# Waiting for direct and for indirect context transfers apart, in the first stage of a perceiver layer

## What was changed

The function that waits for both kinds of transfer now takes the chunk number: at chunk 0 it waits for the direct transfers, at chunk 2 (SURE) for the indirect ones, and it is called inside the loops over chunks, of the scores and of the readout.

```diff
--- before.py
+++ after.py
@@ -310,9 +310,12 @@
                             bass.IndirectOffsetOnAxis(ap=ctx_row[:, part, n:n + 1], axis=0),
                             bounds_check=2 * BC * P - 1, oob_is_err=False).then_inc(ld_kept[part][j % 2], 16)
 
-            def wait_chunks(pe, j, part):
-                pe.wait_ge(ld_sure[part][j % 2], 16 * SURE * HB * (j // 2 + 1))
-                pe.wait_ge(ld_kept[part][j % 2], 16 * (FEW - SURE) * HB * (j // 2 + 1))
+            def wait_chunks(pe, j, part, c):
+
+                if c == 0:
+                    pe.wait_ge(ld_sure[part][j % 2], 16 * SURE * HB * (j // 2 + 1))
+                if c == SURE:
+                    pe.wait_ge(ld_kept[part][j % 2], 16 * (FEW - SURE) * HB * (j // 2 + 1))
 
             def load_further(sp, counts, j):
                 with further(sp, counts, j):
@@ -565,8 +568,8 @@
 
                         if j >= 2:
                             pe.wait_ge(exp_ready, j - 1)
-                        wait_chunks(pe, j, 0)
                         for c in range(FEW):
+                            wait_chunks(pe, j, 0, c)
                             for k in range(KD):
                                 for half in range(HB):
                                     b = HB * j + half
@@ -623,7 +626,7 @@
                                 pe.wait_ge(ld_w, 16)
                             values(pe, j - 2, 3)
                         pe.wait_ge(pT_copied, j + 1)
-                        wait_chunks(pe, j, 1)
+                        wait_chunks(pe, j, 1, 0)
                         for half in range(HB):
                             sum_chunk(j, half, probT[:, j % 2, 0], cbuf[j % 2][:, half, 0, D:2 * D], True, False)
                         with further(pe, counts, j):
@@ -634,6 +637,7 @@
                                 ins.then_inc(r_pv[j], 1)
                             pe.wait_ge(r_pv[j], HB)
                         for c in range(1, FEW):
+                            wait_chunks(pe, j, 1, c)
                             for half in range(HB):
                                 ins = sum_chunk(j, half, probT[:, j % 2, c], cbuf[j % 2][:, half, c, D:2 * D],
                                                 False, c == FEW - 1)
```

## The computation

```python
def _L0_xattn_ref(hidden_states, memory_tokens, memory_mask):
    scale = 1.0 / jnp.sqrt(jnp.asarray(D, hidden_states.dtype))
    scores = jnp.einsum('bsd,bmd->bsm', hidden_states, memory_tokens) * scale
    scores = jnp.where(memory_mask[:, None, :], scores, neg_inf)
    attn = jax.nn.softmax(scores, axis=-1)
    readout = jnp.einsum('bsm,bmd->bsd', attn, memory_tokens)
    ...
x = x + _L0_xattn_ref(_layernorm(x), ctx_2048, mask_BxS2_bk0)
x = x + _L0_attn_ref(_layernorm(x), w_qkv, w_out)
x = x + _L0_ffn_ref(_layernorm(x), ...)
```

## Baseline

| what | value |
| --- | --- |
| time, median of 3 runs | 400.48 us |
| the profiled execution: time, span | 399.79 us, 398.1 us |
| granted TensorE clock, mean | 0.986 |
| TensorE matmul busy | 353.0 us (89%) |
| VectorE, ScalarE, GpSimd busy | 226.4, 183.7, 176.2 us |
| chain that ended last | PE 33%, DMA 17%, issue 5%, DVE 3%, POOL 2% |
| of it: gathers of the expert loop | 12% |
| direct transfers of context, issue to landing | 3.8 us |
| indirect transfers into `cbuf`, issue to landing | 3.3 / 3.7 / 5.4 us (min / median / max) |

### Profiler output for the unedited kernel

The page is one execution under the profiler, slowest core; times in us unless marked ns, Lnnn a source line. Parts: engine busy times, 40 slices in busy tenths (PEclk is TensorE's granted clock), DMA queues, the critical chain, the costliest instruction groups (busy, mean ns, idle before and its releaser), DMA issues.

```text
span 398.1 us, 8574 instructions
## 1 busy us (share of the span) xinstructions
PE 353.0 (89%) x2884; PEld 267.6 (67%) x2885; DVE 226.4 (57%) x618; ACT 183.7 (46%) x364; POOL 176.2 (44%) x191
## 2 busy tenths in 40 slices
PE   2358896989998999899899999999999999999966
PEld 2356462334547565699799988887878779999522
DVE  3601332222558465688588988764445457764675
ACT  9313054121534317355356655555556556679200
POOL 0777750040000001356466766556757656775300
PEclk9999998999999999899899999999999999999999
DMA  7897656079961931169889999999989972326994
GB/s 234 272 328 245 200 184 244 20 216 423 417 199 24 410 126 39 56 207 322 276 300 336 334 340 314 324 320 332 341 294 326 314 285 82 86 79 185 342 399 180
DMA packets 34992, 99.05 MB, mean 249 GB/s; under 512 B 9449, under 2 KB 9577, under 8 KB 34810
## 3 DMA queue, kind: packets, MB, share of 16 engines
q1 hardware_dynamic: 21978, 77.47, 55.0%
q0 software_dynamic: 12960, 20.89, 16.2%
HBM read 97.61 MB, written 17.01 MB: 288 GB/s over the span
## 4 chain that ended last, share of the span: by engine, by line
PE 33%; DMA 17%; issue 5%; DVE 3%; POOL 2%; ACT 1%; POOLq 0%; DVEq 0%
PE bank L1203 19%; DMA gathered<-tokens,idx 12%; PE bank L1210 6%; PE bank L1182 4%; DMA rows<-eo,idx 3%; DMA places<-rows 2%; PE bank L1156 1%; DVE dn_lo L1513 1%; PE bank L1626 1%; POOL rows L1172 1%; POOL gathered L1167 1%; PE bank L1597 1%; DVE hid L1503 0%; ACT sil L1576 0%; DVE hid_hi L1506 0%
## 5 line engine op out<-in xcount | busy, mean ns | idle before, releaser
L1203 PE MATMUL bank<-slotT,places 128*128 128x112 f32 x1008 | 127.6, 281 | 0.0
L1167 POOL DMA_INDIRECT gathered<-tokens,idx x65 | 65.2, 1003 | 127.0 <-DVE idx L1163 100.4
L1203 PEld LDWEIGHTS bank<-slotT,places 128*128 128x128 f32 x1008 | 120.0, 195 | 0.0
L1172 POOL DMA_INDIRECT rows<-eo,idx x65 | 71.1, 1094 | 26.7 <-issue 17.9
L1503 DVE TENSOR_TENSOR hid<-sil,bank 128x112 f32<-128x112 f32 x65 | 17.6, 271 | 60.8 <-ACT sil L1576 58.7
L1581 ACT ACTIVATE eo<-bank 112x512 f32<-112x512 f32 x65 | 38.9, 598 | 28.0 <-PE bank L1210 28.0
L1182 PEld LDWEIGHTS bank<-ident,gathered 112*128 112x128 f32 x260 | 29.1, 142 | 23.4 <-DMA gathered<-tokens,idx 16.1
L1182 PE MATMUL bank<-ident,gathered 112*128 112x112 f32 x260 | 37.2, 266 | 7.3 <-DMA gathered<-tokens,idx 6.3
L1513 DVE TENSOR_TENSOR dn_lo<-places,dn_hi 128x512 fp32r<-128x512 f32 x63 | 43.1, 685 | 0.0
L1576 ACT ACTIVATE sil<-bank 128x112 f32<-128x112 f32 x65 | 17.2, 264 | 51.7 <-PE bank L1203 51.7
L1586 ACT ACTIVATE slotT<-bank 128x448 f32<-128x448 f32 x65 | 35.1, 540 | 11.1 <-PE bank L1182 10.7
(11 more groups left out here) (235 smaller groups left out, 487.8 us busy)
## 6 DMA issues: line engine op xcount, KB each, us to landing
places<-in_w_expert SPq DMA_DIRECT2D x63, 768.0 KB, 7.7
places<-rows SPq DMA_DIRECT2D x7, 1024.0 KB, 9.8
cbuf<-in_ctx_both SPq DMA_DIRECT2D x16, 256.0 KB
places<-in_ctx_both SPq DMA_DIRECT2D x16, 256.0 KB, 3.8
places<-in_w_qkv SPq DMA_DIRECT2D x1, 2048.0 KB, 8.3
last<-in_w_expert SPq DMA_DIRECT2D x2, 768.0 KB, 12.7
gathered<-tokens,idx POOLq DMA_INDIRECT x65, 6.7
rows<-eo,idx POOLq DMA_INDIRECT x65, 7.2
```

The costliest lines, as they stand in the source:

```text
L1167: return nc.gpsimd.indirect_dma_start(gathered[0:slots, b], None, tokens, bass.IndirectOffsetOnAxis(ap=idx[0:slots, u, 0:1], axis=0), boun ...
L1172: return nc.gpsimd.indirect_dma_start(rows, bass.IndirectOffsetOnAxis(ap=idx[0:slots, u, 1:2], axis=0), eo[0:slots, b], None, bounds_check ...
L1203: ins = nc.tensor.matmul(bank[:, 2 + b, half * SL:(half + 1) * SL], gate_w(w, half, k), slotT[:, b, k], start=(k == 0), stop=(k == KD - 1))
```

## On the chip

Run time went down by 0.53%.

With the change the kernel takes 396.84 us (median of 20 runs, 392.77 to 399.99), and the kernel before, in 20 runs beside it, 399.48 us (394.96 to 404.10). The ratio is 0.9947, with a 95% interval of 0.9923 to 0.9971: faster by some 2.1 us of 399.48, at least 1.2 and at most 3.1. The ratios here set aside runs that lie far above the fastest of their own kernel, so they need not be the quotients of the medians.

A forecast was written before the change was run, and what follows sets the result against it. The prediction took the first scores' wait for their last indirect transfer, passed on through SyncE's direct loads to the last scores, as the bound. Sum: 400.5 - 2.0 = 398.5 us, 8 times in 10 between 397.2 and 400.4.

The forecast's parts named there:

- the first scores were held by an indirect transfer alone: First stage, TensorE: first scores begin at 22.02 us after 4.41 us idle, released by their last indirect transfer.
- The estimate of their start without it, near 20.0 us: First scores: TensorE still reads four counts into registers, about 0.6 us per read, so it is ready near 20.0 us.
- The direct transfers, put at about 17.0 us: First scores' direct chunks: issued by 13.24 us, landing some 3.8 us later, about 17.0.
- they would then end 2.0 us earlier: First scores: chunks 0 and 1 run 3.36 us from 20.0, ending about 2.0 us before 27.49.
- the gain reaches the end of the stage through SyncE: First stage: SyncE holds its second set until the first scores end; its direct loads release the last scores at 50.19 us.
- TensorE's own chain would move along by as much: First stage up to the last scores: TensorE's chain has only short gaps, so it too moves by about 2 us.
- the gap ahead of the second scores might be an indirect transfer in truth: Second scores: if their 2.39 us gap is really an indirect transfer, the split covers it as well.
- the split of the readouts brings nothing: Readouts: they wait for ScalarE, not for transfers, so splitting their waits brings nothing.
- the expert loop's gathers might fall worse and cost more than is gained: Expert loop: gathers, 12% of the chain, fall some 3.5 us worse against weight loads, giving 402 us; chance of slower 0.07.

## Afterwards

### Why the prediction was right, and where a step missed

The main cause of the measured gain is that the first tile's scores no longer wait for their last indirect transfer. They start at 19.55 us instead of 22.02, 2.47 us earlier. With this one wait split and all others joint the kernel took 396.86 us, a ratio of 0.9965 (0.9932 to 0.9998) to the kernel before; the whole change has 0.9947 (0.9923 to 0.9971). With all waits split but this one it took 400.03 us, a ratio of 1.0057 (1.0017 to 1.0096).

- That the first scores were held by an indirect transfer alone, while everything else was there: right. The estimate of their start without it, near 20.0 us, was 0.45 us too late. The direct transfers, put at about 17.0 us, came later than that: with 18 transposes added ahead, where TensorE was ready sooner, one of them released the first scores at 18.73 us. In the change they held nothing up.
- That they would then end 2.0 us earlier: this step missed as a fixed length. The prediction moved the 3.36 us of the first two chunks as they stood. In two traces of the change, however, three of the four chunks took 1.95 to 1.98 us, where before only the first did, and the scores ended at 26.32 and 26.27, which is 1.17 and 1.22 us earlier than 27.49. With only the first scores split they ran at full speed from the same start and ended at 23.51, 3.98 us earlier; in two kernels with the whole change and SyncE held behind these scores they ended at 25.29 and 24.92, 2.20 and 2.57 us earlier. So 2.0 lies inside what the traces show, and no one length stands for it. That the slow length is TensorE's low clock is inferred and not shown: it is the length of products at a recorded 0.50, but in the first trace of the change the record says 1.00 there.
- That the gain reaches the end of the stage through SyncE, which waits for these scores before it loads on: SyncE can be the link, but that it alone hands the gain on isn't shown. Wherever a direct transfer released the last scores without a hold, they started a fixed time behind the end of the first: 50.19 - 27.49 = 22.70 us before, 48.98 - 26.32 = 22.66 with the change, 50.94 - 28.37 = 22.57 with all but the first scores split. TensorE's own work up to that wait took as constant a time, though: the transposes just ahead of it ended 22.21, 22.02 and 22.08 us behind the first scores, and the idle time left, 0.50, 0.64 and 0.49 us, is no longer than the 0.52 to 0.99 us of the traces in which no transfer is the releaser. So both chains arrive together, and the releaser alone doesn't tell which one sets the time. With SyncE held until the first exponential the 22.7 became 26.36, TensorE stood idle for 2.56 us, and the kernel took 399.89 us, a ratio of 1.0062 (1.0014 to 1.0109): a late SyncE takes the gain away although the first scores started early.
- That TensorE's own chain would move along by as much: in the first trace of the change it did, from 49.70 to 48.34 us at the end of those transposes. In the second trace and in the one with only the first scores split, the last scores started at 49.26 and 47.95 with no transfer as releaser, so there TensorE's own order, with its gaps, was the bound. SyncE itself reaches the wait for the first scores at about 24.8 us: it stood there for 2.7 us before, 1.6 and 1.5 with the change, and not at all where they ended at 23.51. An earlier end than 24.8 brings nothing more through SyncE.
- That the gap ahead of the second scores might be an indirect transfer in truth: it isn't, before the change. With only the first scores split, the second scores waited for that transfer and started at 27.64 us, while those of before, whose transfers GpSimd issued within 0.1 us of the same times, started at 29.88. After the change the gap was 1.90 us.
- That the split of the readouts brings nothing: nothing contradicts it. With all but the first scores split, readouts among them, no gain was left; why that kernel was slower by 0.6% than the one before stays open.
- That the expert loop's gathers might fall worse and cost more than is gained: TensorE waited 6.3 us for them before, and 9.2 and 4.8 us in two traces of the change, in the first of which they held 15% of the chain instead of 12%. So they did fall worse in one of the two, but by the times it didn't cost more than was gained.

The forecast was 398.5 us, 2.0 less than the 400.48 of then, and 396.84 against 399.48 was measured, 2.1 by the ratio. That the sums agree so closely is partly luck. At the second stage's first product two traces of the change were 1.21 and 0.92 us ahead of the one of before, while the interval of the timed gain is 1.2 to 3.1 us. With only the first scores split it was 1.14 us, although the last scores began 2.24 us earlier. Where the rest lies isn't settled: what follows the stage scatters by 4 us between two traces of the same kernel, too much to read a microsecond from it. Timed once more, the change took 398.15 us against 399.30 beside it, a ratio of 0.9949 (0.9896 to 1.0002): the same size, in a wider interval.

### What to carry to other kernels

Where one wait covers several transfers, look at which lands last and how much work needs only the others; but gain counts only where somebody waits for the end of that work, so look for the engine that starts its next transfers then, and follow it to the wait that it ends. The same work can take another length when it starts earlier: price it with both lengths that the rows show for it (here 1.07 and 1.98 us for the same 16 products), not with the one that it had. When two chains arrive within a microsecond of each other, a gain on one is capped by the other.

### What the runs showed of the hardware

- The same 16 products, at the same start, took 1.09 us in one kernel (19.53 us) and 1.98 in two traces of another (19.55 and 19.57), with 1.98 or 1.99 us of idle time before them in each. The window of 19.5 to 22 us shows a granted clock of 1.00 for the 1.09 and for a 1.98 alike, and 0.50 for the 1.98 us of the kernel with added transposes: the recorded clock and the durations don't go together. Busy transfers don't explain the slow products either: before the change 16 products took 1.06 us from 25.44 us on, with the DMA engines as busy (1.05 from 25.4 to 27.4 us) as beside the slow ones (1.04 from 19.5 to 22 us). The Trainium skill, in "TensorE: Matmul & The Clock Gate" under "Seeing it yourself", warns that the clock events of a trace can be unreliable; these rows agree. The same page, under "What's actually happening", says that the number of slow products varies from run to run of the same kernel; here it was at least 48 of 64 at one time and none of 64 at another, in kernels whose work on TensorE is alike up to that point.
- Behind 18 added transposes, 3.59 us of work that ended 1.2 us ahead of the transposes of tokens, 8 of these took 1.11 us, where before 16 took 3.81; and 2.46 us of idle time later the products were slow again (1.98 us for 16, at a granted clock of 0.50).
- The scores of the third tile stop in the middle of a chunk, where no wait stands: for 0.98 us before the change, some 0.3 in its first trace (the chunk took 1.38 us instead of 1.04), 1.92 in its second, 2.23 with all but the first scores split, 2.32 and 0.66 with SyncE held, and not at all with only the first scores split. The stop comes behind product 11 or 12 of the second chunk; with 18 transposes added, as many pairs of weight load and product as one chunk has, it came behind product 12 of the first (1.71 us). It thus seems to hang on the place in the instruction stream. That it is a fetch of instructions is argued and not shown. The Trainium skill, in "Runtime: NRT & Kernel Launch" under "Instruction fetch mechanics", says that engines stream instructions in blocks and that crossing into the next one is mostly hidden; if it is that, here it was hidden in one trace and cost up to 2.3 us in others.
- SyncE's eight transfers into `places` take 12.4 to 13.9 us, and four alone some 3.64, so 5.1 to 6.7 us pass between the two fours, where the kernel branches over a block that isn't run and the scores that it waits for are done. The same section of that page says that a branch which leaves the instructions at hand makes the engine wait for the fetch of its target. The rows agree with such a cost, without showing its cause.
